# Flamingo block on eight cores: a PSUM bank freed, 42 more wait-free products, new orders

## The chip, the cores and the metric

The kernel runs on all 8 NeuronCores of one Trainium2 chip. Each core computes 8 of the 64 batch rows and no core talks to another. The metric is device microseconds (us) of the slowest core. Engines are named PE (TensorE matmul), PEld (TensorE weight load), DVE (VectorE), ACT (ScalarE), POOL (GpSimd) and SP (the queue that issues all transfers). Cores 0 to 3 and 4 to 7 are the two dies.

## The reference, cut to what matters

```
x: (64, 64, 256)   ctx: (64, 64, 64)
x = x + tanh(g_xattn[0]) * attention(LN(x), ctx)            # 32 query heads of 8, 8 key/value heads
x = x + tanh(g_ffn[0])   * bit_linear FFN(LN(x))            # weights ternary: round(w / mean|w|), hidden 1024
x = x + tanh(g_xattn[1]) * latent attention(LN(x), ctx)     # 16 heads; Wq, w_kc_q, W_qr, W_kr, w_kc_kv, Wo
x = x + tanh(g_ffn[1])   * mixture of 8 experts, top 2, hidden 176 each
bit_linear: gamma_w = mean|w|;  w_dq = clip(round(w / gamma_w), -1, 1) * gamma_w
            x_dq = clip(round(x * 127 / max|x|), -128, 127) / (127 / max|x|);  y = x_dq @ w_dq.T + b
latent scores: (x Wq.T) w_kc_q W_qr . (rope(ctx) W_kr);   output: softmax @ ctx w_kc_kv Wo
```

The weight chain of the latent attention does not depend on x. The kernel multiplies it out first: for each of four groups of four heads, u = W_qr w_kc_q, v = u W_kr, a = Wq v (stored as wA) and b = w_kc_kv Wo (stored as wB).

## The kernel before, in words

A core's 512 rows of x are four tiles (t = 0 to 3) of 128 rows. Every engine runs one list of stages, written out by hand in `in_order`: each stage has a number for each tile or group, and the numbers give its place in that engine's stream. The engine does not overtake: a stage that waits holds everything with a higher number. The numbers are not shared between engines.

Stage by stage for a tile of the first attention: DVE takes the statistics of a row (L194 to L204), POOL the power for the deviation (`rstd`, L215 and L217), ACT normalises (L230), PE transposes the four slices (`a_trans`, L1024, bank 0), ACT copies them out (`a_qevac`, L754) and DVE takes the low part (`a_qlow`, L1563). `a_pass1` (L1036) makes rough scores in banks 1 and 7, DVE takes their maxima (`a_max`, L1554), PE turns the maxima around (`a_maxT`, L1046) and ACT writes them, negated, as extra rows of the operand (`a_nmax`, L728). `a_scores` (L1063 and L1065) makes the scores in banks 4 and 5, ACT takes the exponentials (`a_exps`, L738), `a_weighted` (L1082) multiplies by the values, and `a_outT` (L1095) and `a_final` (L1574 to L1579) finish the tile. The keys of a tile with their masks are made by DVE (`a_keys_high`, L366, tiles 0 and 1) and POOL (L366 for tiles 2 and 3, `a_keys`, L470, for all).

Between these stages PE makes the weight products of a group (`u_product` L983, `v_product` L991, `a_product` L1000, `b_product` L1010), all in bank 2, with ACT and DVE emptying it. Their inputs are loaded by `head_weights` on SP: groups 0 and 1 early, group 2 when group 0's b is done, group 3 when group 1's is.

For the FFN, ACT sums |w| of the three weights (`absolute_sum`, L683, three pieces), PE adds over partitions (`scale_sums`, L959), DVE scales, clips and rounds, and ACT writes the ternary weights (`ternary_out`, L689). Then come `f_trans` (L1111) and the FFN products (`f_prod`, L1134), whose first one ends the part of the kernel in which the change puts its new products.

`warm_up` (L965) issues 12 idle products of 512 columns on zeros (the tile wA before it is written), `keep_warm` (L969) one each at 12 places. Both write bank 2, which the weight products use too: no `keep_warm` stands behind the first `u_product`. Bank 3 holds the turned maxima (`a_maxT`) until the FFN takes it over.

## Time and profile before

| what | value |
|---|---|
| median of 3 runs (lowest, highest) | 172.69 us (171.82, 173.55) |
| the profiled execution | 174.27 us |
| its span on the slowest core (core 6) | 172.5 us |
| spans of the eight cores | 168.8 to 172.5 us |
| mean granted clock of the eight cores | 0.930 to 0.960 |
| PE busy, slowest core | 153.1 us, 89% |
| DVE, ACT, POOL busy | 118.5, 112.5, 100.2 us |
| read from HBM | 16.29 MB |

The profile is one execution, on its slowest core unless a core is named. Its span runs from the first to the last instruction; the execution's time is 1.77 us longer (174.27 less 172.5). The granted clock is the share of full speed that TensorE was given: 1.00 is 2.4 GHz, 0.50 is 1.2 GHz. A busy time on PE is no proof of full use, since products are pipelined.

### The profile page before, as it was taken

The page shows a single profiled execution, that of the slowest core. Times are in us where ns is not written, and L with a number is a line of the kernel's source. Part 1 is how long each engine was busy: PE and PEld are TensorE (multiplying, and loading weights), DVE is VectorE, ACT ScalarE, POOL GpSimd, SP SyncE. Part 2 cuts the span into 40 slices and gives each one's busy share as a digit, 9 for nine tenths or more (in the row PEclk, how much of TensorE's full clock was granted, in tenths as well). Part 3 has the DMA queues.
Part 4 walks back from the last instruction along what each step waited for, and adds up shares of the span by engine and source line. Part 5 has one row for each costly group of instructions (what it writes and reads, how often), then busy time and mean ns, then how long its engine had stood idle before and what let it go on. Part 6 is the DMA issues. An engine that isn't in the chain of part 4 may idle for free.

```text
span 172.5 us, 4419 instructions; the slowest of 8 cores (168.8 to 172.5 us)
## 1 busy us (share of the span) xinstructions
PE 153.1 (89%) x1655; PEld 108.3 (63%) x1658; DVE 118.5 (69%) x275; ACT 112.5 (65%) x219; POOL 100.2 (58%) x168
## 2 busy tenths in 40 slices
PE   7529899974799889999998998899999999999983
PEld 2102237731558484667776776675678999899972
DVE  3199251789695887989984959985589778842421
ACT  2303218787488998866657879997736698762650
POOL 8429904798591546563258365475878354667560
PEclk9955559999579999999999999999999999999999
DMA  7799999900390059000008910000000000001000
GB/s 56 286 290 334 333 314 312 311 29 0 97 327 14 2 120 309 1 0 0 4 2 243 393 40 0 4 0 4 2 4 0 4 4 2 4 0 36 30 30 30
DMA packets 6580, 17.11 MB, mean 99 GB/s; under 512 B 1952, under 2 KB 3360, under 8 KB 5920
## 3 DMA queue, kind: packets, MB, share of 16 engines
q1 hardware_dynamic: 6560, 16.84, 31.8%
q8 instruction: 13, 0.21, 0.5%
q14 instruction: 7, 0.06, 0.1%
HBM read 16.29 MB, written 0.52 MB: 97 GB/s over the span
## 4 chain that ended last, share of the span: by engine, by line
PE 70%; DVE 11%; ACT 9%; issue 5%; DMA 3%; POOL 0%; SPq 0%; DVEq 0%; ACTq 0%; POOLq 0%
PE bank L1408 8%; PE bank L1365 7%; PE bank L1306 5%; PE bank L1192 5%; PE bank L1000 4%; PE bank L1134 4%; DMA kT<-in_kT 3%; PE bank L969 3%; PE bank L1290 3%; PE bank L1063 3%; PE bank L1036 3%; PE bank L1240 2%; PE bank L1065 2%; PE bank L1135 2%; PE bank L1010 2%
## 5 line engine op out<-in xcount | busy, mean ns | idle before, releaser
L215 POOL TENSOR_TENSOR arena<-arena,half 128x1 f32<-128x1 f32 x16 | 9.1, 568 | 16.0 <-DVE arena L204 16.0
L1365 PE MATMUL bank<-arena,w1T 128*128 128x128 f16 x264 | 16.3, 219 | 0.3 <-ACT arena L888 0.3
L230 ACT ACTIVATE arena<-xs,arena 128x256 f32<-128x256 f32 x16 | 9.6, 601 | 10.2 <-POOL arena L217 10.2
L617 POOL TENSOR_TENSOR arena<-arena 128x512 f16<-128x512 f32 (+1 forms) x12 | 12.1, 1015 | 7.1 <-ACT arena L900 7.1
L1408 PE MATMUL bank<-w2T,arena 128*128 128x256 f16 x132 | 15.7, 272 | 0.0
L1365 PEld LDWEIGHTS bank<-arena,w1T 128*128 128x128 f16 x264 | 15.1, 98 | 0.5 <-issue 0.3
L1554 DVE TENSOR_REDUCE arena<-bank 128x8 f32<-128x512 f32 x16 | 10.8, 684 | 6.0 <-PE bank L1036 5.9
L738 ACT ACTIVATE arena<-bank 128x512 f32<-128x512 f32 x16 | 9.1, 595 | 8.7 <-PE bank L1065 8.7
L1036 PE MATMUL bank<-arena 64*128 64x512 f16 x16 | 7.8, 510 | 7.5 <-DVE arena L1554 5.2
L1408 PEld LDWEIGHTS bank<-w2T,arena 128*128 128x128 f16 x132 | 12.7, 98 | 1.4
L1770 DVE SCALAR_TENSOR_TENSOR arena<-arena,bank 128x512 f32<-128x512 f32 (+1 forms) x12 | 7.5, 641 | 8.3 <-PE bank L1387 6.4
L632 POOL TENSOR_TENSOR arena<-arena 128x512 f16<-128x512 f32 x8 | 10.1, 1263 | 5.0 <-ACT arena L852 5.0
L888 ACT ACTIVATE arena<-bank,late 128x128 f32<-128x128 f32 x44 | 12.5, 372 | 0.7 <-PE bank L1365 0.7
L1192 PE MATMUL bank<-arena,wA 128*128 128x128 f16 x192 | 12.4, 220 | 0.5 <-DVE arena L1674 0.3
L624 POOL TENSOR_TENSOR arena<-arena 128x512 f16<-128x512 f32 x8 | 9.2, 1159 | 5.7 <-ACT arena L834 5.7
L1192 PEld LDWEIGHTS bank<-arena,wA 128*128 128x128 f16 x192 | 11.3, 98 | 1.1 <-issue 0.8
L1306 PE MATMUL bank<-wB,arena 128*128 128x256 f16 x96 | 11.5, 273 | 0.0
L900 ACT ACTIVATE arena<-arena 128x512 f16<-128x512 f32 (+1 forms) x12 | 7.0, 594 | 6.6 <-DVE arena L1770 6.6
L1063 PE MATMUL bank<-arena 128*128 128x256 f16 x32 | 9.8, 328 | 1.0 <-ACT arena L728 1.0
L1036 PEld LDWEIGHTS bank<-arena 64*128 64x128 f16 x16 | 1.4, 98 | 13.9 <-DVE arena L1554 6.7
L1306 PEld LDWEIGHTS bank<-wB,arena 128*128 128x128 f16 x96 | 9.2, 98 | 1.5
L1065 PE MATMUL bank<-arena 80*128 80x256 f16 x32 | 9.7, 324 | 0.0
(208 smaller groups left out, 421.7 us busy)
## 6 DMA issues: line engine op xcount, KB each, us to landing
arena<-in_w SPq DMA_DIRECT2D x3, 1024.0 KB, 12.9
arena<-in_Wq SPq DMA_DIRECT2D x4, 512.0 KB, 7.2
arena<-in_Wo SPq DMA_DIRECT2D x4, 512.0 KB, 7.8
arena<-in_Cq SPq DMA_DIRECT2D x4, 384.0 KB, 6.9
arena<-in_w1T SPq DMA_DIRECT2D x1, 1408.0 KB, 8.2
arena<-in_w2T SPq DMA_DIRECT2D x1, 1408.0 KB, 12.5
halves<-in_halves SPq DMA_DIRECT2D x1, 992.0 KB, 19.1
arena<-in_Dq SPq DMA_DIRECT2D x4, 192.0 KB, 5.9
```

The lines of the kernel that those rows point to most:

```text
L230: a.activation(dst, src, ACT.Identity, scale=ln.rs[:, p, :], bias=ln.sh[:, p, :]).then_inc(ln.xn, 1)
L617: g.tensor_tensor(hs[:, p, 1, part], hf[:, p, part], hs[:, p, 0, part], ALU.subtract).then_inc(e_hs, 1)
L632: g.tensor_tensor(cT[:, p, 1, :, half_b], cf[:, b].rearrange("p (k n) -> p k n", k=8), cT[:, p, 0, :, half_b], ALU.subtract).then_inc(l_cl, 1)
L888: last = a.activation(sh4[:, p, j * P:(j + 1) * P], bank[HID4[(p + c) % 2]][:, (j - j0) * P:(j - j0 + 1) * P], ACT.Silu, bias=b1c[:, j:j + ...
L1036: pe.matmul(bank[MAX1[j % 2 if t < 2 else 0]][:, :], qA[0:64, p, b, 2 * gp:2 * gp + 2, :].rearrange("p g n -> p (g n)"), kA[0:64, p, b].re ...
L1063: pe.matmul(dst, kA[:, p, b, 2 * pair:2 * pair + 2, :].rearrange("p k n -> p (k n)"), qA[:, p, b].rearrange("p g n -> p (g n)"), start=Tru ...
L1065: last = pe.matmul(dst, kB[0:80, p, b, 2 * pair:2 * pair + 2, :].rearrange("p k n -> p (k n)"), qB[0:80, p, b].rearrange("p g n -> p (g n) ...
L1192: last = pe.matmul(bank[1][:, k * P:(k + 1) * P], wA[:, wp, c, pair * P:(pair + 1) * P], xT3[:, p, xp, c, :], start=(n == 0), stop=(n == 5))
L1306: last = pe.matmul(bank[7][:, 0:D], cT[:, p, cp, k, :], wB[:, wp, k, :], start=(k == 0 and n == 0), stop=(k == PAIRS1 - 1 and n == 2))
L1365: last = pe.matmul(bank[HID4[(p + c) % 2]][:, (j - j0) * P:(j - j0 + 1) * P], w1T[:, wp, k, j * P:(j + 1) * P], xT4[:, p, xp, k, :], start ...
L1408: last = pe.matmul(bank[6][:, 0:D], hs[:, p, hp, j * P:(j + 1) * P], w2T[:, wp, j, :], start=False, stop=(j == EB - 1 and n == 2))
L1554: v.tensor_reduce(mx1[:, p, gp, 8 * b:8 * b + 8], bank[MAX1[j % 2 if t < 2 else 0]][:, :].rearrange("p (k n) -> p k n", k=8), AX.X, ALU.ma ...
```

## The change

- The idle products read `ones_sum` (ones in float32, 128 x 128, read as bfloat16) in place of the zeroed wA, and write bank 3 in place of bank 2. They still have 512 columns: 256 read twice. DVE no longer zeroes wA; `ones_sum` is the first thing that it fills, and now after the first tile's statistics.
- `keep_warm` is issued at 42 places instead of 12, over the first attention from its beginning to the last tile's scores; 8 of them stand before the first `a_trans`, and `warm_up` (12 products still) now behind it.
- `a_maxT` writes rows 64 to 79 of bank 0 by a product with the identity, where it wrote rows 0 to 15 of bank 3 as a transpose. `a_nmax` reads it there. The waits for the old owner of bank 3 move: `f_trans` waits for the last `a_nmax`, `f_prod(0, 1)` no longer does.
- The loads of a group signal two semaphores: Dq, Cq and ET (for u and v) the one, Wq, Ckv and Wo (for a and b) the other. They are issued in that order, and `a_product` has its own wait. Group 0's loads stand before `tables` and `kTs` instead of behind them.
- `scale_sums` waits for `warm_done` in place of `init_done`, and `init` signals later.
- The numbers of all five lists are new. No stage is dropped or added.

```diff
@@ -134,7 +134,7 @@
-        warm = wA[:, 0, 0, 0:512]
+        warm = ones_sum[:, :].bitcast(BF16)
@@ head_weights(g)
-                for dst, name in ((dq_in, "Dq"), (cq_in, "Cq"), (wq_in, "Wq"), (ckv_in, "Ckv"), (wo_in, "Wo")):
-                    sp.dma_start(dst[:, p], d[name][g]).then_inc(m_ld[p], 16)
+                sp.dma_start(dq_in[:, p], d["Dq"][g]).then_inc(m_ldu[p], 16)
+                sp.dma_start(cq_in[:, p], d["Cq"][g]).then_inc(m_ldu[p], 16)
                 for r in range(2):
-                    sp.dma_start(et_in[RR * r:RR * r + RR, p, :, r, :], d["ET"][g][:, r]).then_inc(m_ld[p], 16)
+                    sp.dma_start(et_in[RR * r:RR * r + RR, p, :, r, :], d["ET"][g][:, r]).then_inc(m_ldu[p], 16)
+                sp.dma_start(wq_in[:, p], d["Wq"][g]).then_inc(m_ldw[p], 16)
+                sp.dma_start(ckv_in[:, p], d["Ckv"][g]).then_inc(m_ldw[p], 16)
+                sp.dma_start(wo_in[:, p], d["Wo"][g]).then_inc(m_ldw[p], 16)
...
+            head_weights(0)
             sp.dma_start(tables[:, :], d["tables"]).then_inc(ld_tables, 16)
             sp.dma_start(kTs[:, :, :], d["kTs"]).then_inc(ld_kTs, 16)
-            head_weights(0)
@@ gpsimd
-                (zero_blocks, (0, 1, 3, 34)),
-                (zero_corners, (2, 5)),
-                (rstd(g, ln1), (6, 8, 11, 19)),
-                (a_keys, (9, 13, 20, 22)),
-                (l_keys, (14, 12, 16)),
-                (a_keys_high, (17, 21)),
+                (zero_corners, (0, 6)),
+                (zero_blocks, (1, 2, 37, 44)),
+                (rstd(g, ln1), (4, 7, 11, 13)),
+                (a_keys, (8, 9, 17, 22)),
+                (l_keys, (12, 14, 15)),
+                (a_keys_high, (16, 19)),
...
@@ scalar, a_nmax
-                             bank[3][0:16, 0:2 * P].unsqueeze(1).broadcast_to([16, 2, 2 * P]),
+                             bank[0][64:80, 0:2 * P].unsqueeze(1).broadcast_to([16, 2, 2 * P]),
@@ scalar
-                (normalise(a, ln1, a_qt), (0, 3, 5, 20)),
-                (a_exps(1), (8, 19, 33, 40)),
-                (a_exps(3), (10, 25, 36, 48)),
-                (absolute_sum, (26, 27, 29)),
-                (ternary_out, (42, 46, 49)),
+                (normalise(a, ln1, a_qt), (0, 3, 8, 9)),
+                (a_exps(1), (10, 21, 33, 46)),
+                (a_exps(3), (14, 24, 39, 50)),
+                (absolute_sum, (26, 27, 29)),
+                (ternary_out, (41, 43, 52)),
...
@@ tensor
             def scale_sums():
-                pe.wait_ge(init_done, 1)
+                pe.wait_ge(warm_done, 1)
...
                 for n in range(WARM):
-                    pe.matmul(bank[2][:, :], warm[:, 0:P], warm, start=True, stop=True)
+                    idle_product()
+
+            def idle_product():
+
+                pe.matmul(bank[3][:, :].rearrange("p (a n) -> p a n", a=2), warm[:, 0:P],
+                          warm.unsqueeze(1).broadcast_to([P, 2, 2 * P]), start=True, stop=True)
 
             def keep_warm(n, p):
 
-                pe.matmul(bank[2][:, :], warm[:, 0:P], warm, start=True, stop=True)
+                if n == 0:
+                    pe.wait_ge(warm_done, 1)
+                idle_product()
...
-                pe.wait_ge(m_ld[p], 112 * (g // 2 + 1))
+                pe.wait_ge(m_ldu[p], 64 * (g // 2 + 1))
...
             def a_product(g, p):
                 pe.wait_ge(m_ve, g + 1)
+                pe.wait_ge(m_ldw[p], 48 * (g // 2 + 1))
...
                 for gp in range(2):
-                    last = pe.transpose(bank[3][0:16, gp * P:(gp + 1) * P], mx1[:, p, gp, :], idf)
+                    last = pe.matmul(bank[0][64:80, gp * P:(gp + 1) * P], mx1[:, p, gp, :], idf, start=True, stop=True)
...
                     pe.wait_ge(a_qe, TILES)
                     pe.wait_ge(a_ql, TILES)
+                    pe.wait_ge(a_nm, TILES)
...
-                        elif k == 0:
-                            pe.wait_ge(a_nm, TILES)
-                        else:
+                        elif k == 1:
                             pe.wait_ge(a_exp, 4 * TILES)
...
-                (warm_up, (0,)),
-                (a_trans, (1, 5, 29, 43)),
-                (a_pass1(0), (2, 12, 38, 51)),
-                (a_pass1(3), (6, 22, 47, 58)),
-                (keep_warm, (7, 8, 9, 10, 11, 15, 18, 19, 20, 21, 24, 25)),
-                (a_maxT, (13, 28, 56, 63)),
-                (a_scores(0), (14, 31, 59, 65)),
-                (a_scores(3), (27, 42, 62, 77)),
-                (u_product, (30, 64, 81, 95)),
-                (b_product, (52, 76, 91, 116)),
-                (scale_sums, (55,)),
-                (f_trans, (84, 90, 96, 105)),
-                (f_prod(0, 0), (86, 92, 99, 109)),
+                (keep_warm, (0, 1, 2, 3, 4, 5, 6, 7, 10, 11, 12, 15, 20, 21, 22, 23, 24, 27, 28, 31, 32, 33, 34, 35, 37, 38, 39, 43, 45, 51, 57, 58, 69, 70, 71, 76, 77, 81, 82, 83, 84, 99)),
+                (a_trans, (8, 19, 44, 64)),
+                (warm_up, (9,)),
+                (a_pass1(0), (13, 26, 53, 68)),
+                (u_product, (16, 89, 106, 124)),
+                (a_pass1(3), (18, 42, 66, 85)),
+                (a_maxT, (25, 50, 74, 90)),
+                (a_scores(0), (30, 56, 87, 96)),
+                (a_scores(3), (47, 63, 92, 107)),
+                (b_product, (67, 103, 119, 137)),
+                (scale_sums, (86,)),
+                (f_trans, (114, 117, 128, 138)),
+                (f_prod(0, 0), (116, 122, 132, 140)),
...
@@ vector
-                v.memset(warm, 0.0).then_inc(warm_done, 1)
+                v.memset(ones_sum[:, :], 1.0).then_inc(warm_done, 1)
                 v.memset(half[:, :], -0.5)
                 v.memset(cpart[:, :, :, :], 0.0)
-                v.memset(klT[64:128, :, :], S_Q * S_K)
-                v.memset(ones_sum[:, :], 1.0).then_inc(init_done, 1)
+                v.memset(klT[64:128, :, :], S_Q * S_K).then_inc(init_done, 1)
...
-                (init, (0,)),
-                (sums1, (1, 5, 11, 15)),
-                (a_keys_high, (4, 8)),
-                (a_max(0), (12, 21, 30, 40)),
-                (b2_rows, (189,)),
+                (sums1, (0, 4, 11, 16)),
+                (init, (1,)),
+                (a_keys_high, (7, 10)),
+                (a_max(0), (13, 24, 30, 37)),
+                (b2_rows, (143,)),
```

## Rows read from the trace of the kernel before

**Rows 1.** Spans and granted clock of two cores.
```profile
core 4: 168.8 us, clock 0.949
core 6: 172.5 us, clock 0.931
```

**Rows 2.** Stretches of core 6: length, busy and count by engine, clock, DMA.
```profile
16.00:26.00 10.00, 9.32 (x29) 2.95 (x28) 4.59 (x8) 2.12 (x4) 5.56 (x5) 0.51 0.99 325
40.00:50.00 10.00, 8.11 (x38) 4.38 (x38) 8.40 (x15) 6.11 (x11) 7.14 (x10) 0.66 0.39 123
65.00:172.00 107.00, 100.63 (x1320) 79.79 (x1322) 75.45 (x186) 74.49 (x158) 60.69 (x108) 1.00 0.13 45
```

**Rows 3.** The same stretches of core 4.
```profile
16.00:26.00 10.00, 9.32 (x71) 5.05 (x71) 4.35 (x9) 5.55 (x11) 6.39 (x5) 0.95 1.01 330
40.00:47.00 7.00, 7.00 (x35) 4.38 (x37) 6.59 (x9) 3.95 (x8) 5.76 (x6) 0.50 0.84 262
65.00:172.00 107.00, 97.07 (x1302) 77.92 (x1298) 72.79 (x175) 71.21 (x154) 58.17 (x101) 1.00 0.09 34
```

**Rows 4.** Order of time on PE, core 6: start, duration, instruction, idle before.
```profile
44.01 0.56 PE L959 MATMUL bank<-wabs,ones_sum 128*128 128x3 f32 x2 [1.11 <-ACT wow L683]
65.20 0.38 PE L1134 MATMUL bank<-wgv,arena 128*128 128x512 bf16 x1
```

**Rows 5.** Order of time on PE, core 4.
```profile
39.77 0.56 PE L959 MATMUL bank<-wabs,ones_sum 128*128 128x3 f32 x2 [0.89 <-ACT wow L683]
61.43 0.59 PE L1134 MATMUL bank<-wgv,arena 128*128 128x512 bf16 x2
```

**Rows 6.** Order of time, all engines, core 6.
```profile
1.18 4.75 PE L965 MATMUL bank<-wA 128*128 128x512 f16 x12 [1.18 <-DVE wA L1475]
1.97 0.17 DVE L1479 MEMSET ones_sum<- 128x128 f32 x1
3.70 0.43 DVE L194 BATCH_NORM_STATS2 arena<-xs 128x6 f32<-128x256 f32 x1 [1.56 <-DMA xs<-in_x]
5.00 0.15 PEld L965 LDWEIGHTS bank<-wA 128*128 128x128 f16 x1 [0.28 <-issue]
5.34 0.10 PEld L965 LDWEIGHTS bank<-wA 128*128 128x128 f16 x1 [0.19 <-issue]
7.98 1.23 DVE L366 TENSOR_TENSOR arena<-khT,early 128x1024 f16<-128x1024 f16 x1 [3.44 <-ACT khT L677]
26.87 1.89 POOL L366 TENSOR_TENSOR arena<-khT,early 128x1024 f16<-128x1024 f16 x1 [5.31 <-PE bank L1065]
```

**Rows 7.** The chain that ended last, core 6: start, length, what.
```profile
15.17 2.25 PE bank L969 x5
18.52 0.59 ACT arena L728
26.70 0.22 PE bank L1046 x2
29.95 0.64 PE bank L991 x4
41.92 2.00 ACT wow L683 x2
```

**Rows 8.** Issues between 3.0 and 8.0 us: KB each, us to landing.
```profile
arena<-in_ET SPq DMA_DIRECT2D x2, 32.0 KB, 8.4
```

**Rows 9.** SP's own issues in order of time.
```profile
7.19 1.33 SPq L384 DMA_DIRECT2D arena<-in_ET  x2
```

**Rows 10.** Core 6, further stretches: length, busy and count by engine, clock, DMA.
```profile
5.00:10.00 5.00, 2.18 (x10) 0.73 (x8) 1.99 (x4) 1.72 (x3) 1.40 (x6) 0.87 0.97 336
10.00:15.00 5.00, 2.36 (x7) 0.74 (x6) 4.94 (x12) 0.93 (x2) 3.29 (x5) 0.50 1.02 296
44.00:65.00 21.00, 19.71 (x166) 13.91 (x168) 17.00 (x38) 16.73 (x27) 11.13 (x19) 0.87 0.40 119
65.00:166.00 101.00, 96.82 (x1287) 76.62 (x1290) 74.71 (x185) 73.97 (x157) 59.37 (x107) 1.00 0.13 45
```

More of the change, by code:

```diff
@@ new lines, in _ @@
+                (f_silu(1), (60, 64, 70, 75)),
+                (f_hevac, (68, 71, 78, 81)),
+                (normalise(a, ln3, l_tr), (74, 83, 86, 92)),
+                (l_tevac, (76, 84, 91, 96)),
+                (l_qevac(0), (79, 88, 94, 103)),
+                (l_values_high, (80, 85)),
+                (l_qevac(1), (82, 90, 99, 109)),
+                (l_nmax, (87, 95, 104, 113)),
+                (l_exps(0), (89, 100, 107, 115)),
+                (l_exps(1), (93, 102, 110, 117)),
+                (w1_high, (97, 98)),
@@ new lines, in _ @@
+                (a_pass1(1), (14, 29, 59, 75)),
+                (u_product, (16, 89, 106, 124)),
+                (a_pass1(2), (17, 41, 62, 79)),
+                (a_pass1(3), (18, 42, 66, 85)),
+                (a_maxT, (25, 50, 74, 90)),
+                (a_scores(0), (30, 56, 87, 96)),
+                (v_product, (36, 94, 108, 126)),
+                (a_scores(1), (40, 60, 88, 98)),
+                (a_scores(2), (46, 61, 91, 100)),
+                (a_scores(3), (47, 63, 92, 107)),
+                (a_product, (48, 97, 113, 129)),
@@ L1471, in _ @@
+                (e_outp(2), (231, 242, 250, 255)))
         @block.vector
@@ new lines, in _ @@
+                (f_xscale, (62, 67, 85, 94)),
+                (f_xround, (63, 70, 86, 95)),
+                (l_zero, (76,)),
+                (f_value(0), (78, 88, 96, 104)),
+                (f_value(1), (83, 89, 97, 105)),
+                (f_hscale, (87, 90, 102, 107)),
+                (f_final, (98, 103, 112, 121)),
+                (sums3, (99, 109, 114, 122)),
+                (moments3, (100, 111, 115, 127)),
+                (variance3, (101, 113, 118, 128)),
+                (l_tlow, (106, 120, 130, 136)),
```

295 lines of the change are left out of this document (133 added, 162 removed).

## The prediction

> **What bounds the kernel now.** I read the spans and clocks of the cores first, because one kernel with no traffic between cores should take the same time on all of them. It does not: core 4 needs 168.8 us and core 6 172.5 us, with mean clocks of 0.949 and 0.931 [rows 1]. So part of the time is the clock, and two cores of one execution give an experiment that is already made.
>
> Then the stretches. From 65 us on both cores show a clock of 1.00 and PE busy nearly throughout, 97.1 and 100.6 of 107 us [rows 2, 3]. Before that the clock falls to half twice. The first time core 6 is still at 0.51 between 16 and 26 us while core 4 is back at 0.95 (1.2 GHz for about 1 us of ten, so until 17 us, against 9.8 us on core 6), and the second time both are low again in the forties [rows 2, 3]. In the first stretch both PEs are busy 9.32 us, but core 6 makes 29 products in it and core 4 makes 71: that busy time is time at half clock.
>
> Two marks cut the kernel in three. The sum of the weights' scales (`scale_sums`) starts at 44.01 us on core 6 and 39.77 on core 4; the first FFN product at 65.20 and 61.43 [rows 4, 5]. First part: 44.0 and 39.8, so the slow clock of the first stretch costs core 6 about 4.2 us. Middle part: 21.2 and 21.7, nearly equal, since both have a slow stretch in it. Last part: 172.5 - 65.2 = 107.3 and 168.8 - 61.4 = 107.4, equal to 0.1 us. So whatever moves the first FFN product moves the end by the same amount, as long as the last part's order does no worse.
>
> **The change part by part.** The forecast stands on core 4 as the core whose first part is nearly undisturbed, since it shows what a clock recovered at 17 us instead of 26 is worth.
>
> *First part, the clock.* Before, 12 idle products start at 1.18 us and end at 5.9 [rows 6]; then PE is busy only 2.18 and 2.36 us of two stretches of 5, and the clock is 0.50 in the second [rows 10]. After, the first idle product waits for `ones_sum`, which DVE fills behind the first statistics, so it starts near 3.70 + 0.43 + 0.17 = 4.3 us [rows 6]. From there 8 products, `a_trans`, 12 and 3 more stand without a hole: 23 at 0.45 us (2.25 for 5 at half clock [rows 7]) are 10.4 us, half of that at full clock. PE thus stays busy from 4.3 to between 11 and 15 us, over the hole in which the clock fell. The 12 before did raise the clock while they ran: the weight load of the last took 0.10 us where the others took 0.15 [rows 6]. I take it that it comes up here too and holds, and the first part then is core 4's, 39.8, or slightly better.
>
> *First part, the other engines.* DVE now takes the second tile's statistics, which need the rest of x, before the first keys. These start at 7.98 us [rows 6] and would start about 1.1 us later. That delays the first rough scores, which follow them, from 9.2 to about 10.4, where the queue of idle products ends anyway. What it gives back: DVE is full between 10 and 15 us (4.94 of 5 [rows 10]), and the statistics have to be made there now or then. The maxima of tile 0 therefore end within 1 us of today. I count zero, bounds -1.5 and +1.5 us. The power on POOL comes under 1 us later (it waits for `init`, now behind the statistics); the 8 products ahead of `a_trans` last until 7.9 us and cover it.
>
> *u_product moved up.* It stands before the third rough score of tile 0. Its data: Dq was issued at 3.99, ET at 7.19 and landed 8.4 us later, 15.6 [rows 8, 9]. With `tables` and `kTs` (384 KB, 1.3 us at the 300 GB/s of [rows 10]) and Wq, Ckv and Wo (1152 KB, 3.8 us) no longer ahead of ET, it lands near 15.6 - 5.1 = 10.5, and never later than 13. PE reaches it at 12. Zero, at worst 1 us. The loads pushed back, `tables` and `kTs`, land near 16 us instead of 10; POOL's rotated keys wait for them, and behind these in POOL's queue the power of tile 3 and then the masked keys of tile 2. In the trace before, the latter wait 5.31 us for tile 0's scores, until 26.87 [rows 6], so there is cover of some us. If it is gone, the keys of tile 2 come late, and its rough scores next.
>
> *The new `a_maxT`.* As transposes two records take 0.22 us; the two float32 products of `v_product` take four records and 0.64 us [rows 7]. So each `a_maxT` is dearer by 0.42 us at most (its 16 stationary columns load faster) and by nothing at least, and it stands on the chain, since ACT's `a_nmax` (0.59 us) and all scores follow it. Four tiles at 0.2 each (half of the bound, for the shorter load): +0.8 us, bounds 0 and 1.7. The Trainium skill ("TensorE: Matmul & The Clock Gate", section Terms) says that transpose mode is 4 times faster for float32. By that factor a product would take 0.44 us and `a_maxT` be dearer by 0.66 us, the four 2.6 us in place of 0.8. The rows' 0.64 against 0.22 is a factor of 2.9, and they decide.
>
> *Middle part.* PE waits 0.89 us for the third sum on core 4 [rows 5] after a loose stretch; then the clock is 0.50 from 40.0 to 47.0 with PE busy all 7.0 us [rows 3]. The change puts 12 idle products into the waits before `scale_sums` (numbers 51 to 84). If they hold the clock, those 7.0 us shrink to 3.5, or to 4.0, since ACT then limits with an `a_nmax` (0.59 us [rows 7]) and exponentials of about the same length. I take -3.0, bounds 0 and -3.5. ACT's order (two ternary weights earlier by a few places) hides under PE here: between 44 and 65 us ACT is busy 16.7 of 21 us, PE 19.7 [rows 10]. The one idle product behind `scale_sums` costs 0.2.
>
> *Last part.* Same work, new orders. The split semaphores and the moved waits (`a_product`, `f_trans`, `scale_sums`) count as nothing: each is for a transfer or a result that is there long before, and behind `a_product` in the queue stands only the weighting of tile 0. PE idles 101 - 96.8 = 4.2 us in it before the final tile [rows 10]; that is all a better order can win, and I see no wait that it adds. `b2_rows` is made earlier on DVE, off the router's chain, for which I count nothing. Zero, bounds -2.5 and +1.5.
>
> *Sum.* 39.8 + 21.7 - 3.0 + 0.2 + 0.8 + 107.4 = 166.9 us of span; less about 0.5, as the first part's clock holds over core 4's own cold 9 to 17 us, 166.4. With the 1.8 us around the span, **168.2 us**. The profiled execution before took 174.27 us, above the median of 172.69, so against the median this is -2.6%.
>
> **The rivals.** *The idle products are in the way (slower).* PE does not overtake, so an idle product ahead of ready work is a delay. Up to the last scores of tile 0 there are 41 instead of 24. If the clock does not come up by about 14 us, the 17 more cost 17 x 0.45 = 7.7 us, and the holes from 5 to 15 us (10 - 4.5 = 5.5 us [rows 10]) take up the rest: +2.2 on top of core 6's 44.0. With `a_maxT` at half clock (+1.6) and the middle part as now: 44.0 + 2.2 + 21.2 + 1.6 + 107.3 + 1.8 = 178.1 us. For it speaks that core 6 spent 2.25 us on five such products at half clock in its chain [rows 7] and stayed slow; against it that 12 in a row from 1.18 us did raise the clock [rows 6]. Chance 0.09.
>
> *The second slow stretch stays.* The idle products before `scale_sums` are 12, at full clock 0.22 us each (half of 0.45), 2.7 us together, against a wait for three sums of some 2 us each on ACT [rows 7]. If they are used up too early, the clock falls again: 168.2 + 3.0 = 171.2 us. Chance 0.13.
>
> *The last part gains too.* Half of its 4.2 us: 166 us. Chance 0.12.
>
> *The change does not do what it says.* Places that wait for nothing fill only holes of which the order knows; if the holes lie elsewhere and the new orders cost what they give, the time stays at 172.7, with 0.07.
>
> **How the numbers follow.** The forecast has 0.59 and its own range from 165.5 to 170.5. The 8-in-10 range goes from the gain in the last part with full bounds, 164.0, to a little above the rival with the second slow stretch, 172.0; outside are the slower rival, half of the unchanged one and little else. A change of under 1% (1.7 us) can't be told from none: faster means below 171.0. Faster: 0.59 + 0.12 + 0.06 = 0.77; same: 0.07 + 0.07 = 0.14; slower 0.09.
>
> **What would show it.** In the changed kernel: a clock near 1.00 between 16 and 26 us on all cores and spans within 1.5 us of each other (first step); `scale_sums` at 39 to 40 us; clock 1.00 behind it and the first FFN product at 58 to 60 (middle step); `a_maxT` as four records of some 0.3 to 0.6 us together; 107 us from the first FFN product to the end. The forecast is wrong if `scale_sums` stays above 42 us, if the clock falls once more ahead of it, or if the last part takes over 109 us.

## The result, and the profile after

The changed kernel takes 171.02 us (median of 11 runs, 170.43 to 173.86); the kernel before, run beside it, 173.31 us (171.82 to 173.91). The ratio is 0.989, with a 95% interval from 0.985 to 0.992: 1.1% faster, where 168.2 us and 2.6% had been forecast. The measured time lies inside the wide range of the prediction (164.0 to 172.0) and above its own range for the forecast (165.5 to 170.5). Executions in which one die was disturbed are left out of all ratios here. The profiled execution took 170.99 us.

Spans and granted clock of three cores of the changed kernel:

```profile
core 2: 168.9 us, clock 0.990
core 3: 166.7 us, clock 1.000
core 6: 169.1 us, clock 0.990
```

Cores 0, 1, 3, 4 and 5 have a clock of 1.00 throughout (166.7 to 167.9 us), cores 2, 6 and 7 lose about 1% of it (168.9 to 169.1 us). Against [rows 1], the clock is back. The page of the slowest core, core 6, with PE's busy tenths and clock tenths in 40 slices, shows where it is still missed:

```profile
PE   1987999999988999998989999499999899999992
PEclk9999999999999999999999999969999999999999
```

One slice is low, around 110 us, behind the only slice with PE busy at 4 tenths. The two marks that cut the kernel in three, in PE's order of time on core 3 (start, duration, what, idle before), `scale_sums` and the first FFN product:

```profile
37.97 0.38 PE L962 MATMUL bank<-wabs,ones_sum 128*128 128x3 f32 x2
...
56.72 0.60 PE L1144 MATMUL bank<-wgv,arena 128*128 128x512 bf16 x2 [0.20 <-ACT arena L767]
```

and the three parts on the same core as stretches (length, then PE, PEld, DVE, ACT and POOL busy with counts, clock, DMA share, GB/s):

```profile
0.00:37.97 37.97, 34.00 (x210) 17.01 (x210) 23.94 (x51) 21.83 (x35) 29.14 (x39) 1.00 0.89 261
37.97:56.72 18.75, 17.42 (x167) 12.61 (x167) 16.14 (x37) 16.11 (x27) 12.63 (x22) 1.00 0.51 139
56.72:166.70 109.98, 100.89 (x1321) 79.41 (x1321) 81.13 (x186) 74.80 (x159) 61.87 (x107) 1.00 0.13 42
```

Set beside [rows 3 to 5] and the prediction (us):

| part | before, core 4 / 6 | forecast | after, cores 0, 1, 3, 4, 5 | after, cores 2, 6, 7 |
|---|---|---|---|---|
| to `scale_sums` | 39.8 / 44.0 | 40.1 | 38.0 to 39.0 | 38.7 to 39.0 |
| to the first FFN product | 61.4 / 65.2 | 59.0 | 56.7 to 57.8 | 57.7 to 57.8 |
| last part | 107.4 / 107.3 | 107.4 | 109.8 to 110.1 | 111.2 to 111.3 |
| span | 168.8 / 172.5 | 166.4 | 166.7 to 167.9 | 168.9 to 169.1 |

(The forecast to `scale_sums` is 39.8 - 0.5 + 0.8, with all of `a_maxT` counted in it.) Up to the first FFN product the change gains 1.2 to 2.3 us more than forecast; behind it, it gives back 2.4 to 3.9. On the slowest core, 166.4 - 1.2 + 3.9 = 169.1.

**Where the last part loses.** PE is busy 100.9 us in it on core 3, as before; it idles 9.1 us, where core 4 before idled 6.7 (107.4 less 100.7). The two longest waits of PE stand together, core 3:

```profile
106.90 0.42 PE L1220 MATMUL bank<-kbd,arena 128*64 128x128 f16 x8 [1.37 <-DVE arena L1676]
...
108.20 0.41 PE L1283 MATMUL bank<-arena,halves 128*128 128x64 f16 x8 [0.88 <-DVE arena L1712]
```

Both are for DVE. The chain of core 6 over the same place (start, length, what) tells what DVE did:

```profile
102.99 1.16 DVE b2s L1547
104.15 0.03 issue
104.18 0.22 DVE b2s L1547
104.40 0.03 issue
104.43 1.63 DVE w1T L1791
106.05 0.88 DVE arena L1702
...
108.44 0.80 DVE arena L1712
```

`b2_rows` (L1547), which the change moved here, is two copies of one form, 1.16 and 0.22 us. And behind the hole the clock falls on core 6 but not on core 3. Stretches of core 6:

```profile
16.00:26.00 10.00, 10.00 (x72) 6.35 (x69) 4.42 (x11) 5.75 (x12) 7.62 (x11) 1.00 0.99 317
...
110.00:120.00 10.00, 9.82 (x146) 6.14 (x145) 6.96 (x12) 5.65 (x11) 5.38 (x5) 0.85 0.01 2
```

The first row is the stretch in which core 6 had 0.51 before [rows 2]. The second is 3 us of ten at 1.2 GHz (0.85 = 0.7 + 0.3 x 0.5); by the table (111.2 to 111.3 us against 109.8 to 110.1) it costs 1.2 us.

**Why one copy takes five times the other.** DVE and POOL on core 3, in order of time:

```profile
101.89 1.09 POOL L628 TENSOR_TENSOR arena<-arena 128x512 f16<-128x512 f32 x1 [0.59 <-ACT arena L855]
101.90 1.41 DVE L1547 COPY b2s<-b2s 32x256 bf16<-32x256 bf16 x2
...
106.91 1.09 POOL L636 TENSOR_TENSOR arena<-arena 128x512 f16<-128x512 f32 x1 [0.99 <-ACT arena L837]
107.27 0.88 DVE L1712 SCALAR_TENSOR_TENSOR arena<-arena 128x128 f16<-128x128 f32 x1
...
108.09 1.09 POOL L628 TENSOR_TENSOR arena<-arena 128x512 f16<-128x512 f32 x1
108.67 0.67 DVE L1690 SCALAR_TENSOR_TENSOR arena<-bank,arena 128x512 f16<-128x512 f32 x1
```

POOL's operation starts at 101.89 and ends at 102.98; the first copy starts 10 ns later and ends at 103.06. L1712 starts while POOL's L636 runs, takes 0.88 us and ends at 108.15, 0.15 behind POOL's end; alone it takes 0.28 (96.35 on this core). L1690, which reads one of its operands from a bank, starts in the middle of POOL's next operation and takes 0.67 us, as elsewhere. The Trainium skill ("SBUF — State Buffer", section "SBUF: two separate sides") says that one port pair is an exclusive lock between GpSimd's operations and certain DVE operations (in a 2-port mode, or with two inputs in SBUF against a GpSimd operation that reads SBUF): the one that starts first has it for the whole instruction, and the other blocks. The trace agrees, with 1.16 against 0.22 us and 0.88 against 0.28 us.

### The profile page after: what moved, and what is told of

It is laid out like the page before. It is cut to its first block, busy times and chain, and to the rows that moved or that the text cites. A ratio compares the mean times of both kernels' runs of the same rounds, so it can differ in the third digit from the quotient of the medians.

```text
span 169.1 us, 4501 instructions; the slowest of 8 cores (166.7 to 169.1 us)
## 1 busy us (share of the span) xinstructions
PE 153.8 (91%) x1696; PEld 109.7 (65%) x1696; DVE 120.1 (71%) x274; ACT 112.7 (67%) x219; POOL 103.9 (61%) x168
## 4 chain that ended last, share of the span: by engine, by line
PE 73%; DVE 10%; issue 5%; ACT 5%; DMA 4%; POOL 1%; SPq 1%; POOLq 1%; DVEq 0%; ACTq 0%
PE bank L1375 8%; PE bank L1316 6%; PE bank L1202 6%; PE bank L1418 6%; PE bank L1144 4%; PE bank L972 4%; DMA xs<-in_x 4%; PE bank L1011 3%; PE bank L1093 3%; PE bank L1300 3%; PE bank L1250 3%; PE bank L1047 2%; PE bank L1021 2%; PE bank L1074 2%; PE bank L1171 2%
## 5 line engine op out<-in xcount | busy, mean ns | idle before, releaser
L215 POOL TENSOR_TENSOR arena<-arena,half 128x1 f32<-128x1 f32 x16 | 12.1, 757 | 14.2 <-DVE arena L204 14.2
L972 PE MATMUL bank<-ones_sum 128*128 128x512 bf16 x54 | 15.9, 418 | 3.5 <-DVE ones_sum L1485 3.5
L620 POOL TENSOR_TENSOR arena<-arena 128x512 f16<-128x512 f32 (+1 forms) x12 | 12.1, 1021 | 7.1 <-ACT arena L903 7.1
L628 POOL TENSOR_TENSOR arena<-arena 128x512 f16<-128x512 f32 x8 | 9.5, 1190 | 8.4 <-ACT arena L855 8.3
L636 POOL TENSOR_TENSOR arena<-arena 128x512 f16<-128x512 f32 x8 | 9.1, 1134 | 8.7 <-ACT arena L837 8.7
L972 PEld LDWEIGHTS bank<-ones_sum 128*128 128x128 bf16 x54 | 5.2, 104 | 10.1 <-issue 3.8
L194 DVE BATCH_NORM_STATS2 arena<-xs 128x6 f32<-128x256 f32 x16 | 6.7, 419 | 6.8 <-DMA xs<-in_x 6.5
L1144 PE MATMUL bank<-wgv,arena 128*128 128x512 bf16 x32 | 9.6, 380 | 0.2 <-ACT arena L767 0.2
## 6 DMA issues: line engine op xcount, KB each, us to landing
halves<-in_halves SPq DMA_DIRECT2D x1, 992.0 KB, 19.5
```

Source lines behind the costliest of these rows:

```text
L215: g.tensor_tensor(ln.rs[:, p, :], ln.ve[:, p, :], half[:, :], ALU.pow).then_inc(ln.rstd, 1)
L620: g.tensor_tensor(hs[:, p, 1, part], hf[:, p, part], hs[:, p, 0, part], ALU.subtract).then_inc(e_hs, 1)
L628: g.tensor_tensor(cT[:, p, 1, :, half_b], cf[:, b].rearrange("p (k n) -> p k n", k=8), cT[:, p, 0, :, half_b], ALU.subtract).then_inc(l_cl, 1)
L972: pe.matmul(bank[3][:, :].rearrange("p (a n) -> p a n", a=2), warm[:, 0:P], warm.unsqueeze(1).broadcast_to([P, 2, 2 * P]), start=True, sto ...
L1144: pe.matmul(dst, xqT[:, p, c, :], wgv[:, c, cols], start=(c == 0), stop=False)
```

## The experiments

All times are against the kernel before, run on the same chip. "Scale" and "FFN" are the starts of `scale_sums` and of the first FFN product, over the eight cores.

| label | edit | time, us | ratio (95%) | scale | FFN | last part |
|---|---|---|---|---|---|---|
| after | | 171.02 | 0.989 (0.985 to 0.992) | 38.0 to 39.0 | 56.7 to 57.8 | 109.8 to 111.3 |
| e1 | `b2_rows` late | 169.71 | 0.981 (0.976 to 0.986) | 37.6 to 41.1 | 56.4 to 59.9 | 108.4 to 109.0 |
| e2 | new orders, then old | 174.75 | 1.011 (1.008 to 1.014) | 37.6 to 39.5 | 56.9 to 58.9 | 111.6 to 114.7 |
| e3 | old orders, then new | 179.31 | 1.040 (1.034 to 1.046) | 39.7 to 43.2 | 61.3 to 65.4 | 111.5 to 114.2 |
| e4 | idle products in the old orders | 174.76 | 1.008 (1.004 to 1.012) | 41.1 to 48.7 | 60.5 to 68.4 | 107.2 to 107.5 |
| e5 | e2, POOL's seam mended | 178.05 | 1.029 (1.022 to 1.037) | 38.1 to 42.0 | 57.3 to 61.2 | 113.9 to 117.2 |
| e6 | none of the 42 idle products | 171.21 | 0.990 (0.986 to 0.994) | 35.6 to 38.6 | 55.2 to 58.4 | 109.8 to 111.8 |
| e7 | without the last 13 | 172.72 | 0.999 (0.994 to 1.003) | 37.7 to 39.7 | 57.0 to 60.0 | 109.8 to 111.2 |
| e8 | group 0's loads back | 175.0 | 1.011 (1.005 to 1.017) | 38.7 to 43.1 | 57.7 to 61.9 | 110.0 to 111.2 |
| e9 | without the first 29 | 171.51 | 0.986 (0.981 to 0.990) | 36.2 to 37.9 | 54.9 to 56.9 | 109.9 to 111.3 |
| e10 | e9 and e1 together | 168.48 | 0.969 (0.965 to 0.973) | 36.3 to 38.3 | 55.0 to 57.0 | 108.4 to 108.7 |
| e11 | e5, ACT's and DVE's seam mended | 178.49 | 1.027 (1.021 to 1.032) | 38.0 to 40.8 | 57.5 to 60.1 | 114.4 to 117.9 |
| e12 | before, `warm_up` behind `a_trans` | 173.14 | 0.999 (0.996 to 1.003) | 38.9 to 41.8 | 61.0 to 65.2 | 107.2 to 108.0 |
| e13 | e10, old orders from the first `l_query` | profiled 169.14 | | 36.7 to 38.5 | 55.5 to 57.5 | 109.6 to 110.1 |
| e14 | e10, `b_product(3)` behind the first `l_query` | profiled 169.03 | | 36.3 to 37.7 | 55.1 to 56.4 | 110.3 to 110.7 |

### e1: one DVE stage back to its late place

```diff
-                (b2_rows, (143,)),
+                (b2_rows, (187,)),
```

> The changed kernel with one stage moved: DVE makes b2_rows right before the last e_scale(2) of tile 0, as before the change, in place of ahead of w1_low(1). Theory A (the early b2_rows, 1.4 us of DVE in front of the reciprocal, is what makes PE wait 1.4 and 0.9 us near 107 us and what lets the clock fall behind it): the waits shrink to under 1 us together, no core shows the fall, time 169.3 to 169.8 us, 1.3 to 1.7 below the change. Theory B (the loss in the last part is spread over many places of the new orders): at most 0.5 us, 170.5 to 171.

The last part becomes 108.4 to 109.0 us, 1.35 us less than on those cores of after whose clock stays at 1.00 (mark for mark: the last `e_outp` ends 106.0 us behind the first FFN product, 107.4 in after). Both copies, start to end, and the stretch 110 to 120 us on core 6 (same columns as above):

```profile
137.47 0.46 DVE L1547 COPY b2s<-b2s 32x256 bf16<-32x256 bf16 x2
```

```profile
110.00:120.00 10.00, 9.71 (x127) 7.13 (x126) 8.27 (x16) 5.57 (x10) 7.44 (x8) 1.00 0.01 2
```

They cost 0.46 us here, and the clock stays at 1.00 in that stretch on all eight cores. The two waits of PE are gone; the longest that is left near them is 0.68 us. Theory A holds in its time (169.3 to 169.8 expected, 169.71 measured) and in its waits. So the early `b2_rows` costs 1.35 us directly, and the fall of the clock on three cores (1.2 us more) did not occur without it in this execution. These figures come from the parts of the profiled executions: the intervals of the two time ratios, 0.985 to 0.992 and 0.976 to 0.986, still touch.

The range of `scale_sums`, 37.6 to 41.1 us, is wider than in after, though nothing ahead of it was changed: on cores 0 and 2 the clock falls near 15 us here. That in after it holds there on all eight cores is therefore partly luck.

### e2, e3, e5, e11: splices at the first FFN product

```diff
-                (f_trans, (114, 117, 128, 138)),
-                (f_prod(0, 0), (116, 122, 132, 140)),
+                (f_trans, (115, 120, 126, 135)),
+                (f_prod(0, 0), (116, 122, 129, 139)),
...
```

(e2: all four engines' new orders to the first FFN tile, the old ones behind it; e3 the other way round. e5 and e11 move a few stages over the seam: e5 POOL's `f_round(0)` from place 40 to 36, e11 ACT's `l_values_high` and DVE's `l_values_low` to later places.)

> The changed kernel's code and its orders up to the first FFN tile (PE up to f_trans 0, ACT up to f_silu(0) 0, DVE up to f_value(0) 0, POOL up to f_round 0); behind that every engine has the remaining stages in the order of the kernel before. Theory 1 (the last part's new orders give back what the clock gains): first FFN product at 57.7 us as in the change, last part back to 107.4 us, time 57.7 + 107.4 + 1.8 = 166.9, at most 168.5 us. Rival (the last part is longer because it starts earlier, against transfers or POOL work that do not come earlier): the last part stays at 110 us and the time at 170 to 171 us.

> The kernel before, with its code and its orders up to the first FFN tile, and behind that the changed kernel's orders. Theory 1: last part 110 us instead of 107.4, time 2.5 us above the kernel before, 175 to 176.5 us. Rival (the last part is longer because it starts earlier): it starts at 61 to 65 us here, so the last part stays at 107.4 us and the time at that of the kernel before, 172.5 to 173.5.

> As e2_new_then_old (the change's orders up to the first FFN tile, the old ones behind), with one stage of POOL moved: f_round(0) ahead of zero_blocks 2 and 3, l_values(2) and rstd of tile 3, which the splice had put in front of it. In e2 the FFN products ended 22.4 us behind the first one instead of 18.3, and everything behind them stood exactly as in the kernel before. Theory 1 (that delay is the splice's, POOL's f_round(0) being late): FFN products end 18.5 to 20 us behind the first, last part 107.5 to 109.5 us, time 167.5 to 169.5. Rival (the old FFN orders cannot run earlier, since something else is late for them): still 22 us, last part 111.5 or more, 172 us or more.

> As e5_seam, with ACT's l_values_high (both) ahead of its l_qevac(1) of tile 0 and DVE's l_values_low(0) next to the second, since in e2 and e5 ACT stood at l_values_high in its old place while POOL's l_values came in their new one, and v_product(3) waited behind it. Theory 1 (the old FFN orders are the shorter ones by 2 us, once nothing is late for them): FFN products end 18.3 to 19 us behind the first, last part 107.4 to 108.4, time 167 to 168.5. Rival: FFN products end 20 us or more behind the first.

None of the theories' numbers came. e2 is as early as after at the first FFN product, and behind the first `l_query` it takes 88.5 to 90.4 us, on four cores like before (88.4 to 88.7); but its FFN block takes 23.0 to 24.9 us, 2 to 4 more than after's and 4 to 6 more than that of before. PE's two long waits in it, core 1 of e2:

```profile
62.85 0.60 PE L1144 MATMUL bank<-wgv,arena 128*128 128x512 bf16 x2 [2.05 <-ACT arena L767]
68.93 0.94 PE L1001 MATMUL bank<-arena 128*128 128x128 f32 x4 [2.01 <-ACT arena L697]
```

PE waits for ACT, which does the stages that the two orders divide differently, and on five of the eight cores the clock falls once between 65 and 74 us. Mending POOL's seam, and then ACT's and DVE's, made it longer (113.9 to 117.2, 114.4 to 117.9). These four kernels show that these orders can't be cut at this place without a loss; on the last part they decide nothing.

### e4: 44 single idle products in the old orders

```diff
-                (keep_warm, (0, 1, 2, 3, 4, 5, 6, 7, 10, 11, 12, 15, 20, 21, ...)),
-                (u_product, (16, 89, 106, 124)),
+                (keep_warm, (2, 3, 4, 5, 6, 7, 10, 11, 12, 13, 14, 15, 16, 17, ...)),
+                (u_product, (44, 96, 113, 127)),
```

> The changed kernel's code (bank 3 free, a_maxT as a product into bank 0, split semaphores, earlier loads of group 0) with all orders of the kernel before, and 32 idle products more than that has (44 in all), placed where PE stood idle: 6 ahead of the first rough score, 8 ahead of the third, 18 in the stretch before scale_sums. Theory 1 (the gain of the first part is the clock; the new orders of the first part add little): clock near 1.00 throughout, scale_sums near 40 us, first FFN product near 59.5 us, time 59.5 + 107.4 + 1.8 = 168 to 169.5 us. Rival (the new orders bring the gain of the first part): first FFN product at 61 us or later, time 170.5 us or more.

Slower than before by 0.8%; the time is on the side of the rival (170.5 us or more). The cores of one execution, the longest of twelve (177.40 us), show what idle products do at either clock:

```profile
core 0: 167.9 us, clock 1.000
core 1: 171.8 us, clock 0.980
core 2: 175.6 us, clock 0.951
```

```profile
12.00:28.00 16.00, 14.46 (x49) 5.46 (x50) 6.84 (x14) 4.80 (x9) 9.37 (x10) 0.57 1.00 339
```

The second fence is core 2 between 12 and 28 us: 49 matmuls in 14.46 us of PE at a clock of 0.57. Core 0 makes 110 in the same 16 us, busy 14.45 us, at 1.00. Core 0 reaches `scale_sums` at 41.1, core 2 at 48.7 us. With the clock up all the time, core 0 still needs 2 to 3 us more than after's cores to that mark. That much is the new orders' own, as far as the places of the idle products count as a part of them. The other timed runs show the same pattern: cores at a mean clock of 1.00 take some 168 us, those at 0.97 some 172 to 173. The last part is 107.2 to 107.5 us on all eight cores, as before: e4 has all of the change's code, so the moved waits, the bank and the loads cost nothing there, and what lengthens the last part in after is the new orders.

### e6, e7, e9: which of the idle products are worth their time

```diff
-                (keep_warm, (0, 1, 2, 3, ..., 43, 45, 51, 57, 58, 69, 70, 71, 76, 77, 81, 82, 83, 84, 99)),
+                (keep_warm, (22, 28, 29, 40, 41, 42, 47, 48, 52, 53, 54, 55, 70)),
```

(This is e9, with the last 13 kept and the list renumbered. e7 keeps the first 29; e6 has none. `warm_up` stays in all.)

> The changed kernel without its 42 single idle products; the 12 of warm_up stay. Theory 1 (the idle products hold the clock, and the clock is what the first part gains): the clock falls in the first 30 us and again near scale_sums on every core, first FFN product at 61 to 64 us, time 173 to 176 us. Rival (the new orders bring the gain and the idle products only fill holes): first FFN product at 58 us or earlier, time 171 us or less.

> The changed kernel without the last 13 of its 42 single idle products, those from number 51 on, of which 12 stand ahead of scale_sums. Theory 1 (they hold the clock through the stretch of ACT's sums): clock at half for some us behind scale_sums, middle part 21 to 22 us instead of 18.8, time 173 to 174 us. Rival (PE has no hole there any more that is long enough): middle part 18.8, scale_sums up to 1 us earlier, time 170 to 171 us.

> The changed kernel without the first 29 of its 42 single idle products; the 13 from number 51 on and the 12 of warm_up stay. Theory 3 (read from e6_no_keep, where scale_sums came at 36 us but the middle part took 22 us: the early idle products cost 2.5 us, since the new orders hold the clock by themselves there, and the late ones gain 3): scale_sums at 36 to 37 us, middle part 18.8 to 19.1, first FFN product at 55.5, last part 110 to 111.2, time 167.5 to 169.0. Rival (the late ones hold the clock only where the early ones held it before): middle part 21 to 22 us, time 170.5 to 171.5.

e6 is as fast as after (171.21 us; 173 to 176 was expected by Theory 1, 171 or less by its rival). Without any of the 42, the clock holds through the first part on seven cores and falls around `scale_sums` on six. Core 0 of e6, and below it core 2, the one on which it fell early:

```profile
11.00:35.00 24.00, 20.65 (x154) 11.43 (x154) 18.45 (x35) 16.73 (x29) 21.06 (x19) 1.00 1.01 322
36.00:40.00 4.00, 3.87 (x21) 2.66 (x23) 3.44 (x7) 3.17 (x7) 2.71 (x5) 0.50 0.90 181
40.00:44.00 4.00, 4.00 (x28) 2.21 (x25) 2.90 (x3) 1.61 (x4) 3.75 (x4) 0.65 0.81 245
```

```profile
16.00:24.00 8.00, 7.36 (x32) 3.88 (x31) 4.62 (x11) 3.73 (x7) 6.34 (x9) 0.57 1.00 333
```

The middle part of e6 takes 21.8 to 22.3 us on six cores; on cores 2 and 5 it takes 19.1 (both have 1.00 there). e7 splits in the same way: 19.1 to 19.3 on six cores, 21.7 and 22.0 on two, and its time, 172.72 us, lies between its two expectations. With the last 13 (after, e9) it is 18.8 to 19.0 on all. So the late idle products save 3 us on those cores that would fall, and the early 29 delay `scale_sums` by 1 to 2 us. The two effects cancel over the 42.

Whether the early 29 guard the clock is less plain. With them and the early loads, in six kernels whose first part is that of after (after, e1, e2, e5, e7, e11), it falls between 10 and 30 us on 6 of 48 profiled cores; without them (e6, e9, e10, e13, e14) on 9 of 40. The difference is too small to call either way. For e9 it decides the outcome: its marks came as expected, but its time is 171.51 us, where Theory 3 had 167.5 to 169.0 and the rival 170.5 to 171.5. On four of its cores the clock falls at 16 to 17 us (0.57 to 0.67 between 16 and 20 us), on three near 108, and in every timed run the core that ends last has a clock of 0.98 or less. Against after (0.986 and 0.989) e9 gained nothing that can be told from none.

### e8: the loads of group 0 behind the tables again

```diff
-            head_weights(0)
             sp.dma_start(tables[:, :], d["tables"]).then_inc(ld_tables, 16)
             sp.dma_start(kTs[:, :, :], d["kTs"]).then_inc(ld_kTs, 16)
+            head_weights(0)
```

> The changed kernel with group 0's loads issued behind tables and kTs again, as in the kernel before. Theory (the early u_product needs them): PE waits for ET about 1.3 us longer near 12 us, everything up to the first FFN product is 0.5 to 1.3 us later, time 171.5 to 172.3. Rival (the wait is covered by DVE's maxima): no difference above 0.3 us.

175.0 us: 4 us more than after, and above what the theory had (171.5 to 172.3). Where PE stands for the loads, core 0 (waits: total, times, longest):

```profile
PE bank L993 <- DMA arena<-in_ET: 2.5, 1, 2.5
```

In after this wait is 0.5 to 0.6 us on three cores and absent on five. In e8 it is 1.1 to 2.5 us on seven cores, and on these seven the clock falls between 13 and 21 us and `scale_sums` comes at 41.1 to 43.1 us. Core 6 of e8 does not wait, keeps 1.00 there and is at `scale_sums` at 38.7. In the timed runs the cores divide in the same way: those at a mean clock of 1.00 take 167.1 to 168.6 us, as in after, and those at 0.97 take 172.3 to 173.7, and every run has some at 0.97 or less. So the late loads cost their wait and, with it, the clock.

### e10: both repairs

> e9_late_keep with b2_rows as late as in e1_b2_late. If both effects add up: first FFN product at 55.5 us, last part 108.6, time 165.5 to 167.0. If not (one is covered by the other): 167.5 or more.

168.48 us, 3.1% faster than before and clearly faster than the change as it was made. The marks are those expected (first FFN product at 55.0 to 57.0 us, last part 108.4 to 108.7), but the time is above the 165.5 to 167.0 of the case that both effects add up: in the profiled execution the clock falls at 16 to 17 us on cores 0 and 6, and in four of the six timed runs the core that ends last has a clock of 0.97 or 0.98. Its slowest and fastest core:

```profile
core 1: 165.7 us, clock 1.000
...
core 7: 163.6 us, clock 1.000
```

The gain over e1, whose interval lies apart (0.976 to 0.986 against 0.965 to 0.973), is what the early 29 idle products cost: 1.2%, 2 us. Beside the early `b2_rows` (e9 against after) the same step brought 0.3%, which is none: there other falls of the clock ended last.

### e12: the old kernel with its warm-up moved

```diff
-                (warm_up, (0,)),
-                (a_trans, (1, 5, 29, 43)),
+                (warm_up, (1,)),
+                (a_trans, (0, 5, 29, 43)),
```

> The kernel before with one stage moved: the 12 products of warm_up stand behind the first a_trans instead of ahead of it. Theory 3 (what holds the clock in the first 30 us of the change is that no hole is left, and not the count of idle products): the clock is still low in the hole from 12 us on, the first rough score is 3 us later, scale_sums at 41 to 46 us, time 173 to 176 us. Rival (the place of the 12 is what matters): clock 1.00 until 35 us on all cores, scale_sums below 40 us, time 171 us or less.

Core 6, in the first part and behind it:

```profile
10.00:15.00 5.00, 3.56 (x17) 1.26 (x15) 4.60 (x12) 1.20 (x2) 3.60 (x5) 1.00 1.01 290
16.00:26.00 10.00, 9.32 (x79) 5.26 (x78) 5.58 (x10) 5.91 (x14) 7.16 (x6) 1.00 1.01 337
40.00:50.00 10.00, 10.00 (x69) 6.27 (x68) 9.02 (x12) 6.20 (x12) 6.93 (x9) 0.62 0.65 172
```

By this one swap the first slow stretch of [rows 2, 10] is gone on five cores; on cores 0, 4 and 5 (0.59 to 0.64 between 16 and 20 us) some 3 us of it are left. `scale_sums` comes at 38.9 to 41.8 us instead of 39.8 to 44.0. The time is unchanged: the middle part is 21.7 to 23.7 us, as the clock falls in it on every core, and the slowest core decides. Neither forecast came whole: the place of the 12 products matters, as the rival had it, and the time does not follow.

### e13, e14: two cuts at the first latent product

```diff
-                (l_query(0), (117, 126, 133, 144)),
-                (e_outp(2), (202, 213, 221, 226)))
+                (l_query(0), (117, 125, 133, 145)),
+                (e_outp(2), (204, 216, 222, 226)))
...
```

> e10 (new orders, 13 late idle products, b2_rows late) with the old orders of all four engines from the first l_query on; the seam lies where both orders stand nearly alike. Last part in e10 108.4 to 108.7 us, of which 87.7 behind the first l_query; before 107.4, of which 88.5 (with b_product(3), 1.0 us). If the loss of the last part is made in the FFN block alone, the stretch behind the first l_query stays within 0.3 us of 87.7 and the whole at 168.5 us. If the new latent and expert orders lose something themselves, this kernel is faster than e10, down to 167.5 us with a last part of 107.5.

> e10 with b_product(3) and its two copies put back behind the first l_query, where the kernel before has them. If the early place of this product costs the FFN block more than its own 1.0 us, because it delays the last tile's products and what ACT makes of them, the first l_query starts at 19 us behind the first FFN product or earlier (20.8 in e10) and the last part takes 107.5 to 108.0 us. If it only moves 1.0 us of work, the first l_query starts at 19.8 and the last part stays at 108.4 to 108.7.

No ratio is given for these two: the four timed runs of each took 168.26 to 172.29 us and 169.03 to 187.44. What follows reads their profiled executions; times count from the first FFN product. In e13 the old end takes 89.1 us behind the first `l_query` (20.9 to 110.0), against 87.8 for the new end in e10 and 87.5 for the same old end before (88.5, less 1.0 for `b_product(3)`, which stood there). PE's longest wait in it, core 0:

```profile
80.22 1.54 PE L1202 MATMUL bank<-arena,wA 128*128 128x128 f16 x24 [1.49 <-DVE arena L1690]
```

Neither expectation of e13 came. Against the old end in the kernel before, the new latent and expert orders lose 0.3 us; the same old order is 1.6 us slower behind the new FFN block. The wait above says that DVE comes out of that block late; that the splice itself costs something, as the earlier ones did, is not ruled out. In e14 the first `l_query` comes 0.5 us earlier (20.4), neither the 1.0 of mere moving nor the 1.8 expected of the theory that blamed this product, and the last part is 2 us longer (110.3 to 110.7), with one wait of 1.3 us for the copy of the moved product. That product's early place is not the cause.

## Why the prediction was right or wrong

*First part, the clock: near in time, half wrong in cause.* The idle products start at 3.48 us (4.3 worked out); PE on core 6 of after:

```profile
3.48 3.60 PE L972 MATMUL bank<-ones_sum 128*128 128x512 bf16 x8 [3.48 <-DVE ones_sum L1485]
...
7.43 3.40 PE L972 MATMUL bank<-ones_sum 128*128 128x512 bf16 x15
...
12.15 1.10 PE L993 MATMUL bank<-arena 96*64 96x128 f32 x16 [0.46 <-DMA arena<-in_ET]
```

From 4 to 11 us there is no hole, and 16 to 26 us has 1.00 on all cores, with `scale_sums` at 38.0 to 39.0 against the 39 to 40 named as the sign. The other sign of this step, spans within 1.5 us of each other, did not come: they differ by 2.4 us, by the later fall of the clock. And I credited the clock to the 42 idle products. e6, without them, has 1.00 up to 35 us on seven of its cores, which reach the mark 2 to 3 us earlier; on core 2 it fell to 0.57, and the mark came at 38.6. `warm_up` behind `a_trans`, `u_product` moved up and its earlier loads fill PE's hole with work that must be done anyway (e12 and e8 take one each). What is better than forecast here is the new orders themselves: e4's two cores with a clock of 1.00 throughout, in the old orders, are at `scale_sums` at 41.1 and 41.2 us, 2 to 3 later, where the prediction counted the other engines' new orders as zero.

*u_product and its loads: the zero held for after, but was no property of the step.* PE waits at most 0.6 us for ET, which on core 6 came at 12.1 us and not at the 10.5 worked out. The loads at their old place cost 4 us (e8), a clock mechanism that the prediction had in hand and did not connect to this step.

*`a_maxT`: right.* It is four records and 0.43 to 0.54 us against 0.22 [rows 7], both at full clock, core 6's chain:

```profile
16.67 0.54 PE bank L1057 x4
```

Four tiles cost 0.8 to 1.3 us at most, within the bounds of 0 and 1.7. The Trainium skill's factor of 4 ("TensorE: Matmul & The Clock Gate", section Terms), which made 2.6 us of it, was not seen here: the factor is 2 to 2.5, with the 16 columns of weights.

*Middle part: right.* Forecast 21.7 - 3.0 + 0.2 = 18.9; measured 18.8 to 19.0, with the clock at 1.00. e6 and e7 confirm the cause on cores of one execution: 3 us for the fall of the clock. The rows were misread in one place that changes nothing: core 4's 97.1 us of PE in the last part are not of 107 us but of the 103.8 up to the end of its span.

*Last part: the step that failed.* "I see no wait that it adds" and "`b2_rows` is made earlier on DVE, off the router's chain, for which I count nothing": the forecast was 107.4 and the upper bound 108.9; it was 109.8 to 111.3. Term by term:
- `b2_rows`, counted as nothing, costs 1.35 us (e1, e10). It went off one chain onto another, the sums of the latent attention, behind which the first `l_context` and the next maxima stand. I had looked at where it left, not at what stands behind it where it arrives. It was also dearer than its form: one of the two copies ran beside POOL (1.16 against 0.22 us).
- The fall of the clock behind that hole costs 1.2 us on three cores and so on the slowest. The prediction had the clock's price and looked for holes ahead of the FFN only. The five kernels with the new orders and an early `b2_rows` (after, e6 to e9) show it between 104 and 117 us on 21 of 40 profiled cores; the three with a late one (e1, e10, e14) on none of 24. So it is the waits behind the early `b2_rows` that let the clock fall, though not on every core that has them.
- 1.0 to 1.2 us stay. e13 puts them in the FFN block and what it leaves behind: this block takes 20.8 us to the first `l_query` where it took 18.9, of which 1.0 is `b_product(3)` moved in. DVE is busy 18.1 us in it against 16.9: PE reaches it about 4.7 us earlier and DVE does not. On core 3 three operations of the first attention's last tile stand behind the first FFN product, none before:

```profile
57.86 0.35 DVE L1583 RECIPROCAL arena<-bank 128x32 f32<-128x32 f32 x1
58.24 0.42 DVE L1586 TENSOR_TENSOR arena<-bank,arena 128x256 f32<-128x256 f32 x1
58.70 0.51 DVE L1588 SCALAR_TENSOR_TENSOR xs<-arena,gT,xs 128x256 f32<-128x256 f32 x1
```

These 1.28 us are of the right size, and this is argued, not shown: no run took that work away, and e14 rules out only the early `b_product(3)`. The cause of these 1.0 to 1.2 us stays open. If the argument holds, my premise "whatever moves the first FFN product moves the end by the same amount" is true of PE's queue alone: before, slow stretches of PE gave DVE time to catch up, and a clock that is granted throughout takes this slack away. Against it stands e4's core 0, whose clock is 1.00 throughout: its old orders keep a last part of 107.4 us, though the first FFN product comes at 60.5 and the middle part has shrunk to 19.5.

DVE's work also grew without a new operation. Groups in the last part, first core 4 before (its line for L1712 and L1707 is L1703 and L1698), busy, mean ns:

```profile
L1703 DVE SCALAR_TENSOR_TENSOR arena<-arena 128x128 f16<-128x128 f32 x4 | 1.2, 291 | 0.1
L1698 DVE TENSOR_SCALAR arena<-arena,late 128x128 f16<-128x128 f32 x4 | 1.1, 280 | 0.1
```

and core 3 of after:

```profile
L1712 DVE SCALAR_TENSOR_TENSOR arena<-arena 128x128 f16<-128x128 f32 x4 | 2.4, 612 | 0.0
L1707 DVE TENSOR_SCALAR arena<-arena,late 128x128 f16<-128x128 f32 x4 | 1.8, 446 | 0.1
```

Over the whole last part, DVE's operations exceed the shortest record of their form in these kernels by about 6.5 us before, 10.6 in after, 8.4 in e1 and e10, 6.4 in e13 (sum over all records of one core). So the new latent order brings DVE and POOL together more often; how much of this PE ever waits for is not shown.

*The rivals.* Idle products in the way: after did not get slower by them, but it is what happened in e4 on the cores with a low clock, and at full clock the early 29 still cost up to 2 us. The second slow stretch stays: it did in e6 and e7 on some cores, not in after; that the rival's 171.2 us is next to the measured 171.02 is chance. A gain in the last part: the opposite came. The change as a whole was worth what the prediction said up to 57 us and a little more, and the missing 2.7 us of the slowest core's span (169.1 against 166.4) lie all behind it.

## What to carry to other kernels

Before adding idle products, move real work, with its loads, into PE's hole: here that held the clock through the first part on most cores without them, and idle products paid for certain only just ahead of one known wait. When a stage is moved on an engine that does not overtake, price what stands behind its new place and which other engine runs beside it there, even for half a microsecond of copies. And a forecast that shortens a slow stretch should ask of every other engine whether it had used that stretch to catch up, which was argued here and not shown.

## What the runs showed of the hardware that I had not expected

- A copy and a two-input operation of DVE on SBUF that start under a POOL operation of 128x512 end only with it: 1.16 against 0.22 us for the copy, 0.88 and 1.00 against 0.28 us for L1712. An operation with one input in PSUM (L1690) that starts in the same place is not delayed (0.67 us).
- The clock, once up, stayed up through thin work: 20.65 us busy of 24 on e6's core 0, with waits of up to 0.88 us in it, at 1.00. Then it fell to 0.50 on six cores and not on two, for the same program; of these two, core 5 had held 1.00 as well, and core 2 had fallen earlier.
- The full clock can be granted to all cores of the chip at once: in after it is 1.00 on all eight up to 108 us, and on core 3 over all of its 166.7 us, with PE busy 152.3 us.
- The same program on eight cores is eight draws: in after all eight have the waits of 1.4 and 0.9 us near 107 us, and on three of them the clock falls. The slowest core sets the time.
